# Two attention stages of an eight-core, two-layer kernel: a block's tail taken up inside the next block, and window copies moved from ScalarE to VectorE

### What is the reference?

```python
# L1_attn: 16 heads of 64, distances clipped to -64..64
score = jnp.einsum('bhqd,bhkd->bhqk', q, k) + jnp.einsum('bhqd,qkd->bhqk', q, pe_k)
attn = jax.nn.softmax(score, axis=-1)
ctx = jnp.einsum('bhqk,bhkd->bhqd', attn, v) + jnp.einsum('bhqk,qkd->bhqd', attn, pe_v)
...
# L1_ffn, in each of its 2 layers: 8 heads of 64, windows of 512 looking back one window
sim = jnp.einsum('bhwid,bhwjd->bhwij', bq, bk)
mask = (i < j) | (i > j + WINDOW) | (j == -1)
sim = jnp.where(mask, -jnp.finfo(sim.dtype).max, sim)
attn = jax.nn.softmax(sim, axis=-1)
out = jnp.einsum('bhwij,bhwjd->bhwid', attn, bv)
```

### What does the change do?

In the first attention `b2_tail()` is called at the fourth key tile of the next block (`kt == 3`), not after its sixteenth. In the windowed attention the copies of K and Q run on VectorE and no longer on ScalarE; TensorE waits for VectorE's last write alone.

```diff
             for kt in range(NTT):
+                if kt == 3:
+                    b2_tail()
                 k0 = 128 * kt
...
                      q.matmul(o, l, r, start=st, stop=False), None)
-            b2_tail()
             p.op("tensor", lambda q: q.matmul(pb[0:1, 0:512], zbuf[0:1, 0:1], MQS[0:1, 0:512],
...
             if last_p2b[b]:
-                p.wait("scalar", s_tr, last_p2b[b])
                 p.wait("vector", s_tr, last_p2b[b])
+            p.drain("vector")
             if w == 0:
-                p.op("scalar", lambda q, o=ke_ap(b, 0, 64, 512, 1024), kt=ktile, r0=hb0:
-                     q.activation(out=o, in_=kt[r0:r0 + 64, 0:512], func=AF.Copy))
+                p.op("vector", lambda q, o=ke_ap(b, 0, 64, 512, 1024), kt=ktile, r0=hb0:
+                     q.tensor_copy(out=o, in_=kt[r0:r0 + 64, 0:512]))
             else:
-                p.op("scalar", lambda q, o=ke_ap(b, 0, 64, 0, 1024), kt=ktile, r0=hb0,
+                p.op("vector", lambda q, o=ke_ap(b, 0, 64, 0, 1024), kt=ktile, r0=hb0,
                      a=(w - 1) * 512:
-                     q.activation(out=o, in_=kt[r0:r0 + 64, a:a + 1024], func=AF.Copy))
-            cps = p.op("scalar", lambda q, o=qe_ap(b, 0, 64, 0, 512), qt=qtile, r0=hb0, a=q0:
-                       q.activation(out=o, in_=qt[r0:r0 + 64, a:a + 512], func=AF.Copy), s_se)
+                     q.tensor_copy(out=o, in_=kt[r0:r0 + 64, a:a + 1024]))
+            p.op("vector", lambda q, o=qe_ap(b, 0, 64, 0, 512), qt=qtile, r0=hb0, a=q0:
+                 q.tensor_copy(out=o, in_=qt[r0:r0 + 64, a:a + 512]))
             cpq = p.op("vector", lambda q, o=qe_ap(b, 64, 65, 0, 512):
                        q.memset(o, 0.0), s_ve)
...
             p.wait("tensor", s_ve, cpq)
-            p.wait("tensor", s_se, cps)
```

### What did one profiled run look like?

One profiled execution on the slowest core, in us unless ns is written; L12 is line 12 of the kernel. 1 busy time (PEld: TensorE's weight loads), 2 busy tenths in 40 slices (PEclk: granted clock), 3 DMA queues, 4 the chain that ended last, 5 costly groups with the idle time before them and its releaser, 6 DMA issues.

```text
span 10559.2 us, 59605 instructions; the slowest of 8 cores (10497.6 to 10559.2 us)
## 1 busy us (share of the span) xinstructions
PE 5307.3 (50%) x19111; PEld 2021.8 (19%) x19111; DVE 2654.8 (25%) x3849; ACT 1760.1 (17%) x3137; POOL 839.7 (8%) x813
## 2 busy tenths in 40 slices
PE   4353454555555545555455554233359743334794
PEld 2111121111111111111111211111124211111341
DVE  5746311000000000000000032522241144233314
ACT  2100001222222222222222201022201001221100
POOL 0000000000000000000000000211111021111010
PEclk7675785555555555555555576555578765556896
DMA  3000230111111111111111111000013200000231
GB/s 56 9 4 0 48 41 25 38 38 38 37 38 37 34 38 38 38 38 37 37 37 34 38 49 33 0 0 0 0 18 31 29 11 0 0 0 5 26 34 64
DMA packets 458421, 285.23 MB, mean 27 GB/s; under 512 B 307482, under 2 KB 403995, under 8 KB 454027
## 3 DMA queue, kind: packets, MB, share of 16 engines
q0 software_dynamic: 222240, 81.89, 6.7%
q1 hardware_dynamic: 180588, 120.34, 4.2%
q10 hardware_dynamic: 55296, 79.19, 2.0%
HBM read 227.39 MB, written 118.96 MB: 33 GB/s over the span
## 4 chain that ended last, share of the span: by engine, by line
PE 43%; DVE 17%; DMA 15%; ACT 13%; issue 6%; SPq 3%; DVEq 1%; POOL 1%; ACTq 1%; POOLq 0%; PEld 0%; PEldq 0%
DMA sc_amax<-amaxc 7%; ACT xb L1128 6%; PE pm L1133 6%; DMA sc_qre<-wm 5%; PE pm L1903 3%; PE pb L1924 3%; SPq L49 3%; DVE wm L971 2%; PE pm L1111 2%; PE pm L1425 2%; PE pb L1145 2%; PE pm L1969 2%; PE pb L1969 2%; PE pm L1121 2%; ACT wm L1017 1%
## 5 line engine op out<-in xcount | busy, mean ns | idle before, releaser
L971 DVE RECIPROCAL wm<-pm 1x512 f32<-1x512 f32 x64 | 214.5, 3352 | 3976.4 <-PE pm L967 3976.4
L1128 ACT ACTIVATE xb<-pm 128x512 bf16<-128x512 f32 x1024 | 611.4, 597 | 1603.6 <-PE pm L1121 920.8
L1133 PE MATMUL pm<-xb,U 128*65 128x512 bf16 x576 | 340.9, 592 | 605.4 <-ACT xb L1128 605.4
L1683 DVE TENSOR_REDUCE amaxc<-pm 128x1 f32<-128x640 f32 (+4 forms) x256 | 182.3, 741 | 1032.5 <-PE pm L1679 1031.4
L49 POOL DMA_DIRECT2D wj<-sc_qre x128 | 70.5, 553 | 4246.6 <-PE pm L1116 2152.9
L1011 PE MATMUL pb<-wj 128*128 128x512 bf16 x256 | 146.6, 585 | 503.4 <-ACT wm L1017 467.6
L1728 ACT ACTIVATE xb<-pb 128x512 bf16<-128x512 f32 x448 | 244.3, 595 | 706.1 <-PE pb L1717 705.5
L1705 PE MATMUL pb<-wm,zbuf 1*65 1x512 bf16 x64 | 38.6, 603 | 592.3 <-DMA wj<-sc_amax 592.3
L1111 PE MATMUL pm<-qer,wj 128*128 128x512 bf16 (+4 forms) x576 | 308.1, 535 | 0.0
L1121 PE MATMUL pm<-wj 128*128 128x512 bf16 (+4 forms) x576 | 287.9, 500 | 0.0
L220 PE MATMUL pm<-xb,wj 128*128 128x512 bf16 x512 | 138.9, 439 | 283.9 <-ACT U L231 261.5
(11 more groups left out here) (435 smaller groups left out, 9533.9 us busy)
## 6 DMA issues: line engine op xcount, KB each, us to landing
sc_qre<-wm ACTq DMA_DIRECT2D x256, 256.0 KB, 2.0
xb<-sc_e SPq DMA_DIRECT2D x256, 128.0 KB, 2.3
wm<-l1f_w POOLq DMA_DIRECT2D x116, 256.0 KB, 4.2
sc_xspill<-xr SPq DMA_DIRECT2D x16, 1024.0 KB, 14.4
wm<-W_qkv POOLq DMA_DIRECT2D x48, 256.0 KB, 4.1
sc_e<-xb ACTq DMA_DIRECT2D x112, 96.0 KB, 2.0
sc_e<-xb SPq DMA_DIRECT2D x112, 96.0 KB, 1.9
xin<-x SPq DMA_DIRECT2D x16, 512.0 KB, 3.8
```

Source lines behind the costliest of these rows:

```text
L971: p.op("vector", lambda q, c2=ctxp: q.reciprocal(out=srow[0:1, 0:512], in_=c2[64:65, 0:512]))
L1128: q.activation(out=o, in_=i_, func=AF.Exp), s_se)
L1133: q.matmul(o, l, r, start=st, stop=False), None)
```

### How fast was the old version?

| what | value |
|---|---|
| median of 2 runs | 10570.15 us |
| the profiled execution's own time | 10560.87 us |
| its span, slowest core (7) | 10559.2 us |
| spans of the 8 cores | 10497.6 to 10559.2 us |
| PE busy | 5307.3 us, 50% |
| DVE busy | 2654.8 us, 25% |
| ACT busy | 1760.1 us, 17% |
| POOL busy | 839.7 us, 8% |
| mean granted TensorE clock, 1200 to 6600 us | 0.58 |
| reciprocal of a block's tail (L971), on DVE | 3352 ns, 64 times |

### Did it help?

New time over old: 0.982, so faster.

| what | before | after |
|---|---|---|
| median on the same chip | 10546.04 us (10 runs) | 10385.33 us (11 runs) |
| ratio | | 0.982, 95% interval 0.978 to 0.986 |
| the profiled execution's own time | 10560.87 us | 10398.41 us |
| its span, slowest core | 10559.2 us (core 7) | 10396.8 us (core 3) |
| spans of the 8 cores | 10497.6 to 10559.2 us | 10151.1 to 10396.8 us |

The kernel is 1.8% faster by the ratio, with an interval of 1.4% to 2.2%. Within the profiled execution the cores lie further apart than before, 246 us and not 62 us.

What follows compares the result with a forecast made beforehand. The prediction took each windowed-attention step as a serial chain delayed by ScalarE's copy, and the first attention's tail as only moving. It summed 10570 - 138 - 27 = 10405 us, 1.6% faster, range 10310 to 10490.

Steps and rivals of the forecast that it cites:

- TensorE no longer queues behind ScalarE's copies: Windowed attention: the first score matmul's 2.30 us wait for ScalarE's Q copy, 138.5 us over 62 waits, goes; minus 138 us.
- the chain starts earlier as a whole: Windowed attention: TensorE goes straight on from its last score matmul, so the maxima's round trip starts earlier; minus 138 us.
- the prediction's slower case: Tail's loads 4 us later in 48 blocks, 192 us; GpSimd mask selects leave 69 us of windowed gain; about 10690 us.
- the moved tail: First attention, fourth key tile: 43 us gained in 16 blocks, 16 us lost in 32 later blocks; net minus 27 us.
- The hidden transposed-score wait: First attention, fourth key tile: the tail hides TensorE's 3.2 us load wait; net gain 2.7 us in 16 blocks, 43 us.
- the tail's new wait for its skewed loads: First attention, moved tail: waits some 0.5 us for its own four loads; in 32 later blocks 16 us lost.
- The granted clock: Dense stretches around the moved tail: the clock may shift either way by a microsecond or two per block.

### Why was the prediction right, and the one term that was wrong?

The prediction was 10405 us, 1.6% faster; measured were 1.8% (1.4% to 2.2%) and, for the same kernel in a second measurement, 1.4% (1.0% to 1.8%). That the sum of 165 us came so near the 161 us between the two medians is in part luck: 27 us of it did not come true, and the cores of one execution differ by more than that.

**The main cause: TensorE no longer queues behind ScalarE's copies.** Before, the first score matmul of each windowed step waited 2.30 us for two ScalarE copies that stood in its list behind the last exponentials; this summed to 138.5 us over 62 steps. With the copies on VectorE alone the kernel took 0.9852 of its time, with both changes 0.9864 on the same chip. The two windowed stages of core 3 fell by 143 us together, against the 138 us forecast. By the first ratio the whole kernel gained some 190 us; its interval reaches down to 148 us, and what lies between, no run isolates.

**Where the copies stand in the queue was the cause, not which engine makes them.** The prediction left this open: it said that VectorE is free early. With the same copies on ScalarE, only placed before the exponentials of the step before them, the kernel took 0.9856 (0.9783 to 0.9929): the same gain within that interval. VectorE's shorter copies (0.42 and 0.28 us against 1.04 and 0.62) bought nothing that could be measured. The Trainium skill's page "ScalarE: Activation LUTs", section "What ACT_TABLE_LOAD costs", gives 186 ns plus 0.833 ns per element for an activation with immediate scale and bias. An estimate from it for 1024 elements is 1039 ns; the trace with the copies moved on ScalarE has 1042 ns.

**That the chain starts earlier as a whole** was argued, not measured: the round trip of the maxima, which ends TensorE's next wait of 8.18 us, starts earlier when the scores do. It held: the earlier start went through to the end of the stage, with a round trip as long as before (15.2 us on core 3 in both). GpSimd's mask selects did become a new wait for the tail of a step (24.7 to 114.2 us on core 3), which is the mechanism by which the prediction's slower case gave back half of the gain; but they cost nothing, because the wait for the maxima behind them shrank by the same 89 us.

**The term that was mis-sized: the moved tail, forecast at minus 27 us.** With the tail's move alone the first attention became 8 us shorter (4325 us against 4333 us, means of eight cores), with both changes 1 us, and the kernel's time showed nothing: 0.9985 (0.9937 to 1.0033). The hidden transposed-score wait was sized well: 51 us forecast before the tail's own wait is set against it, and 60 us measured on core 3 (258.4 to 198.4 us), 56 us as the mean of the cores.

The step that failed is the tail's new wait for its skewed loads, forecast at 0.5 us in 48 blocks, 24 us. It measured 62.7 us in those blocks on core 3, 1.3 us each, and 48 us as the mean of the cores, 1.0 us each. The forecast went by one block of the kernel before, and its landing time was right there: 3159.9 us forecast, 3159.93 us in the trace. But in that block TensorE was free for the tail only 1.74 us after the last of the four loads was issued (3158.04 to 3159.78), the latest value of the 48 blocks on that core; their mean is 1.26 us. The loads landed 1.99 us after the last issue in the mean, and a matmul starts some 0.25 us after the landing that it waits for. So all blocks of the kernel before give an estimate of 1.99 + 0.25 - 1.26, about 1.0 us, which is what was measured. The forecast's own two times differ by 0.1 us, so its 0.5 us was not worked out from them either. In one block of the kernel after, on core 3, TensorE was free 1.30 us after the last issue (3173.68 to 3174.98) and the tail started after 2.84 us (3176.52). On that core 60 us were won and 63 us lost.

**The granted clock** was named as a risk of a microsecond or two per block. No shift is seen: from 1700 to 6070 us it is 0.54 on core 3 before and after, near 1.2 GHz, the lower of its two levels.

### What carries over to other kernels?

When an engine's work list ends a step with the preparation of the next one, look at whether the next step's first consumer waits for it; moving the preparation ahead of the long part of the list, on the same engine, can be worth as much as moving it to an idle engine. When work with a load in front of it is moved earlier, size the new wait over all the blocks, from when the load lands and from when the engine arrives, since one block can be the extreme; and set it against every wait that the move hides: here the two nearly cancelled. And on eight cores ask what a change does to the slowest pair: a gain that only some pairs see is not in the time.

### What did the runs show of the hardware that was not expected?

The maxima's small round trip (four stores of 128 four-byte rows, then one load of 1 KB) has two lengths. Counted from the end of the negated maxima on VectorE to the start of the matmul that waits for them, and averaged over the 32 steps of a stage, it took 14.6 to 15.6 us on all cores of the profiled run before; after, it took 12.5 to 12.7 us on cores 0 and 1 and 14.9 to 15.4 us on cores 2 to 5, in one execution. It goes by pairs of cores, and it goes with how far apart the two cores of a pair are, each counted from its own first instruction (that the two start together is assumed; no trace shows it). Cores 0 and 1 after entered the first windowed attention at 6722.4 and 6743.6 us, 21 us apart; with the tail's move alone they entered at 6733.4 and 6761.4 us, and their round trips took 12.1 to 12.4 us, while cores 2 and 3 entered at 6777.9 and 6773.2 us and took 14.7 to 15.0 us. Over the seven traces there are 56 stages of a pair. In the 14 where its cores entered 12 us or more apart, the pair's mean round trip was 12.0 to 14.0 us; in the other 42, 9 us or less apart, it was 14.7 to 15.8 us, but for one at 8.8 us with 12.1 us.

In the slow case the store's landing grows on one core of the pair (9.1 us in place of 6.6) and the load's on the other (4.7 us in place of 2.2), as if each core's small packets waited behind the other's. Too little bandwidth is not what is seen: the stretch from 6640 to 7530 us of the kernel before moves 0 GB/s by the profile. The Trainium skill's page "HBM Reference", section "Specifications (TRN2)", says that the two cores of a memory domain share its bandwidth. With 0 GB/s moved, that rule does not explain these waits; which resource makes the small transfers wait, and whether a pair is such a domain, is shown by no run here. Nor was it tried to set the cores of a pair apart on purpose, so the link between their distance and the round trip is seen across the seven traces, but not forced.
